# A six-layer local-attention transformer inside one program: a shorter inverse root, a bias folded into a weight tile, keys kept in a ring, and another order of steps

## The chip, the cores and the metric

The kernel runs on one core of one Trainium2 chip. The metric is the device time of one execution in microseconds (us). The program computes four layers one after another; the change touches one stage of the second layer.

## The reference, cut to what matters

The stage is a transformer of depth 6 over 8 blocks of 512 tokens and 128 features (4096 tokens in all; the inputs of the whole program are fp32).

```
for i in range(6):
    x = attn_layer(shift_tokens(x), Wqkv[i], q_scale[i], k_scale[i], Wo[i]) + x
    x = ffn_layer(shift_tokens(x), ln_g[i], ln_b[i], W1[i], b1[i], W2[i], b2[i]) + x

# attn_layer: 16 heads of 64; q = l2norm(q) * qs, k = l2norm(k) * ksc, both then rotated
#   (q * cos * scale + rotate_half(q) * sin * scale; k with 1/scale);
#   each window of 32 queries sees its own 32 keys and the 32 before them,
#   softmax of 8 * q.k under a mask, times v, then @ Wo
# l2norm(t) = t / max(||t||, 1e-12)
# ffn_layer: layer norm (eps 1e-5), hg = xn @ W1 + b1, a, gate = split(hg),
#   a * gelu(gate) @ W2 + b2, hidden width 341
```

## The kernel before

`l1_transformer` treats each block of 512 tokens as four tiles of 128. Even blocks use slot 0, odd blocks slot 1; a slot has its own tiles and four PSUM banks, two for its front program and two for its back program.

The front program of a tile (`FRONT`): `proj` projects queries (j = 0) and keys (j = 1) to 1024 columns each; `square` (ScalarE) squares and copies them; `norms` (VectorE) sums the squares of each head; `root` forms the inverse norm for 32 numbers per partition; `scale` multiplies by it; `rotate` multiplies by cosines on VectorE and by sines on GpSimd; `turn` transposes both terms on TensorE and adds them in PSUM; `q_ev` and `k_ev` copy the result to `qT` and `kT`; `v_mm` and `v_ev` (two each) form and copy the values `V` of the four windows.

The back program (`BACK`): `scores` puts the mask into PSUM with a product of `ident_bf` and adds the products of `qT` and `kT`; `lower` subtracts the maximum; `exp`; `p_turn` and `p_ev` transpose the weights into `PT`; `den` sums and inverts; `sum` multiplies `PT` with `V`; `norm`; `o_turn`, `o_ev`, `out`, `x_add`. After four tiles comes the feed-forward part (`FFN`): `f_mm` to `f_norm` shift and normalise, `hid`, `gate`, `hmul` form the hidden tile `H` in three chunks of 128, 128 and 85 rows, `f_out` multiplies with `W2` and adds the bias, `f_add` adds to x.

A matmul of fp32 operands appears in the trace as two matmuls, each with a weight load; so the 80 score products of a tile are 160 records, and the 64 value products 128. The `turn` and the transposes appear once each.

`kT` is a pair of tiles that change roles from one tile of 128 tokens to the next. The first window of a tile needs 32 keys out of the tile before and 32 out of its own, which are two products of 32 columns; the other three windows are one product of 64 columns each.

`inverse_root` works on integers first (a shift, a multiply and add that form the starting value) and then does three Newton steps of three operations. With the guard that its callers do ahead of it (`max` with 1e-24, or adding EPS), it is 13 operations on VectorE, nearly every one waiting for the one before.

Each engine works in the order in which its instructions are written. One list `order` serves all of them. `taken_by_readiness` writes it: it merges four programs (front and back of both slots), takes at each point the step that could start first by the lengths in `LENGTH` and the dependences in `needs`, and shifts that start by the bonus in `EAGER`. Weights are double buffered by layer; SP loads those of layer l once the blocks of layer l-2 are done.

Of the kernel before, what the change touches and what calls it, by code (L numbers as in the profile page):

```python
# [9 lines left out]
I32 = mybir.dt.int32  # L10
# [4 lines left out]
P = 128  # L15
# [838 lines left out]

def inverse_root(e, own, r, v, t):

    e.tensor_scalar(t.bitcast(I32), v.bitcast(I32), 1, None, ALU.logical_shift_right).then_inc(own.up())
    e.wait_ge(own.sem, own.n)
    e.tensor_scalar(r.bitcast(I32), t.bitcast(I32), -1.0, float(0x5F3759DF), ALU.mult, ALU.add).then_inc(own.up())
    e.tensor_scalar(v, v, -0.5, None, ALU.mult).then_inc(own.up())  # L860
    e.wait_ge(own.sem, own.n)
    for _ in range(3):
        e.tensor_tensor(t, r, r, ALU.mult).then_inc(own.up())
        e.wait_ge(own.sem, own.n)
        e.tensor_tensor(t, t, v, ALU.mult).then_inc(own.up())
        e.wait_ge(own.sem, own.n)
        e.scalar_tensor_tensor(r, t, 1.5, r, ALU.add, ALU.mult).then_inc(own.up())
        e.wait_ge(own.sem, own.n)


def window_mask(c, ctx, name):
# [15 lines left out]
    shift_mm=(("PE", 0.55),), shift_ev=(("ACT", 1.3),), proj=(("PE", 1.84),), square=(("ACT", 1.95),), norms=(("DVE", 1.2),),  # L887
    root=(("DVE", 2.8),), scale=(("DVE", 1.26),), rotate=(("DVE", 1.3), ("POOL", 2.8),), turn=(("PE", 1.78),), q_ev=(("ACT", 1.03),),
    k_ev=(("ACT", 1.03),), v_mm=(("PE", 0.95),), v_ev=(("ACT", 1.03),), scores=(("PE", 2.25),), lower=(("DVE", 2.5),), exp=(("ACT", 1.06),),
    p_turn=(("PE", 0.93),), p_ev=(("ACT", 1.03),), sum=(("PE", 1.48),), norm=(("DVE", 1.23),), o_turn=(("PE", 0.93),), o_ev=(("ACT", 1.03),),  # L890
    out=(("PE", 1.88),), x_add=(("DVE", 0.28),), f_mm=(("PE", 0.57),), f_ev=(("ACT", 1.3),), f_turn=(("PE", 0.57),), f_norm=(("DVE", 5.6),),
    n_turn=(("PE", 0.6),), n_ev=(("ACT", 0.78),), hid=(("PE", 1.84),), gate=(("ACT", 0.69),), hmul=(("DVE", 0.75),), f_out=(("PE", 5),),
    f_add=(("DVE", 0.69),), den=(("DVE", 1.55),),
)

EAGER = {
    "f_norm": -1, "out": 4.5, "root": -1.5, "norm": -1, "lower": -1, "q_ev": 1, ("norms", 0): -2.5, ("rotate", 0): -1, "f_turn": 8.5,
    "p_ev": -0.5, "o_ev": -0.5, ("square", 1): 0.5, "k_ev": 1, ("scale", 1): -1, ("v_ev", 1): -0.5, ("square", 0): 0.5, "x_add": -0.5,
}
# [11 lines left out]
def needs(name, it):  # L911

    n, j = name if isinstance(name, tuple) else (name, None)
    last = step_before(it)
    old = lambda *steps: [(s, last) for s in steps if last]
    here = lambda *steps: [(s, it) for s in steps]
    if n == "shift_mm":
        return dict(PE=([("f_add", (it[0] - 1, it[1]))] if it[0] else []) + [(("v_ev", 1), last + (TPS - 1,)) for _ in range(1) if last])
    if n == "proj":
        return dict(PE=here(("square", 0)) if j else old(("v_ev", 1)) if it[2] else [("shift_ev", it[:2])])  # L920
    if n == "square":
        return dict(ACT=here(("proj", j)) + old(("turn", j)))
    if n == "rotate":
        return dict(DVE=old(("turn", j)), POOL=here(("scale", j)))
    if n == "turn":
        return dict(PE=here(("rotate", j), "q_ev" if j else ("square", 1)))
    if n == "q_ev":
        return dict(ACT=here(("turn", 0)) + old("scores"))
    if n == "k_ev":
        return dict(ACT=here(("turn", 1)) + old("scores"))  # L930
    if n == "v_mm":
        return dict(PE=here(("v_ev", 0) if j else "k_ev"))
    if n == "v_ev":
        return dict(ACT=here(("v_mm", j)) + old("sum"))
    if n == "scores":
        return dict(PE=here(("v_ev", 1)) + (old("x_add") if it[2] else [("f_add", last[:2])] if last else []))
    if n == "f_mm":
        return dict(PE=[("x_add", it + (TPS - 1,))])
    if n == "hid":
        return dict(PE=here(("hmul", j - 1) if j else "n_ev"))  # L940
    chain = dict(shift_ev="shift_mm", norms=("square", j), scale=("square", j), gate=("hid", j), hmul=("gate", j), f_out=("hmul", 2))
    chain.update(zip(BACK[1:], BACK))
    chain.update(zip(FFN[1:6], FFN))
    chain.update(den="exp", p_ev="p_turn", f_add="f_out")
    return {e: here(chain[n]) if n in chain else [] for e, _ in LENGTH[n]}
# [26 lines left out]
def l1_transformer(c, ins, xn):  # L972
    DI = ins["L1_ffn_W2"].shape[1]
    rows = [P, P, DI - 2 * P]
    PAIRS, WINDOWS, WK = HEADS // 2, P // WIN, 2 * WIN
    with ExitStack() as ctx:
# [5 lines left out]
        wts = [dict(qkv=sb("qkv", [P, 3 * INNER]), wo=sb("wo", [P, 8, P]), w1=sb("w1", [P, 2 * DI]), w2=sb("w2", [P, 3, P]),  # L982
                    b1=sb("b1", [P, 2, 3]), b2=sb("b2", [1, P]), gb=sb("gb", [P, 2]), qs=sb("qs", [P, 2, HD]),
                    rot=sb("rot", [P, 4, TPS, HD])) for _ in range(2)]
        slots = [dict(bank=4 * s, xsT=sb("xsT", [P, WIN + SEQ]), raw=sb("raw", [P, 2, HEADS, HD]),
                      A=sb("A", [P, 2, HEADS, HD]), B=sb("B", [P, 2, HEADS, HD]), ss=sb("ss", [P, 2, HEADS]),
                      inv=sb("inv", [P, 2, HEADS]), tmp=sb("tmp", [P, 2, HEADS]),
                      V=sb("V", [P, WINDOWS, PAIRS, HD]), qT=sb("qT", [P, PAIRS, P]), kT=[sb("kT", [P, PAIRS, P]) for _ in range(2)],
                      E=sb("E", [P, PAIRS, 2, WK]), m=sb("m", [P, 2, PAIRS]), den=sb("den", [P, PAIRS, 2]),
                      PT=sb("PT", [P, PAIRS, P]), H=sb("H", [P, 3, SEQ]), st=sb("st", [P, TPS, 6]), mv=sb("mv", [P, TPS, 2]),  # L990
                      r=sb("r", [P, TPS]), var=sb("var", [P, TPS]), t=sb("t", [P, TPS])) for s in range(2)]
        for sl in slots:
            for kT in sl["kT"]:
                c.dve.memset(kT[:, :, :], 0.0)
            c.dve.memset(sl["xsT"][:, :], 0.0)
        c.barrier()

# [44 lines left out]
        def sp(e):  # L1042
            for l in range(DEPTH):
# [8 lines left out]
                for j, r in enumerate(rows):  # L1052
                    e.dma_start(w["w2"][0:r, j, :], src("W2")[j * P:j * P + r, :]).then_inc(s, 16)
                    for half in range(2):
                        e.dma_start(w["b1"][0:r, half, j:j + 1], src("b1")[half * DI + j * P:half * DI + j * P + r].rearrange("(p a) -> p a", a=1),
                                    allow_slow_non_contiguous=True).then_inc(s, 16)
                e.dma_start(w["b2"][:, :], row(src("b2"))).then_inc(s, 16)
                for j, n in enumerate(("ln_g", "ln_b")):
# [14 lines left out]
        def pe(e):  # L1073
            for name, it in order:
# [53 lines left out]
                elif name == "scores":  # L1128
                    e.wait_ge(v_ev, nth["v_ev", it + (1,)])
                    if t:  # L1130
# [5 lines left out]
                    for j in range(PAIRS):  # L1136
                        for par in range(2):
                            r = slice(64 * par, 64 * par + 64)
                            for q in range(0, P, WIN):
                                o = c.ps[q:q + WIN, bb + par, j * WK:(j + 1) * WK]  # L1140
                                if q:
                                    i = mm(c, o, qT[r, j, q:q + WIN], kT[t % 2][r, j, q - WIN:q + WIN], False, True)
                                else:

                                    mm(c, o[:, 0:WIN], qT[r, j, q:q + WIN], kT[1 - t % 2][r, j, P - WIN:], False, True)
                                    mm(c, o[:, WIN:], qT[r, j, q:q + WIN], kT[t % 2][r, j, 0:WIN], False, True)
                    i.then_inc(scored)
# [5 lines left out]
                elif name == "sum":  # L1153
                    e.wait_ge(p_there, nth["p_ev", it])
                    for j in range(PAIRS):
                        for par in range(2):
# [41 lines left out]
                elif name == "f_out":  # L1198
                    e.wait_ge(h_there, nth["hmul", it + (2,)])
                    H = sl["H"]  # L1200
                    for u in range(TPS):
                        o = c.ps[:, bb, u * P:(u + 1) * P]
                        for j, n in enumerate(rows):
                            mm(c, o, H[0:n, j, u * P:(u + 1) * P], w["w2"][0:n, j, :], j == 0, False)
                        i = mm(c, o, c.ones[0:1, :], w["b2"][:, :], False, True)
                    i.then_inc(f_out)

        def act(e):
            for name, it in order:
# [32 lines left out]
                elif name == "k_ev":  # L1242
                    e.wait_ge(turned, nth["turn", it + (1,)])
                    if before(it):
                        e.wait_ge(scored, nth["scores", before(it)])
                    e.activation(kT[t % 2][:, :, :], turned_view(bk), ACT.Copy).then_inc(qk_ev)
                elif name[0] == "v_ev":
# [38 lines left out]
        def dve(e):  # L1286
            for name, it in order:
# [22 lines left out]
                elif name == "root":  # L1310

                    both = lambda t_: t_[:, :, :].rearrange("p a h -> p (a h)")
                    e.wait_ge(own.sem, own.n)
                    e.tensor_scalar(both(ss), both(ss), 1e-24, None, ALU.max).then_inc(own.up())
                    e.wait_ge(own.sem, own.n)
                    inverse_root(e, own, both(inv), both(ss), both(tmp))
                    sl["root_own"] = own.n
# [33 lines left out]
                elif name == "f_norm":  # L1351
# [7 lines left out]
                    e.wait_ge(own.sem, own.n)  # L1359
                    e.tensor_scalar(var[:, :], mv[:, :, 1], EPS, None, ALU.add).then_inc(own.up())  # L1360
                    e.wait_ge(own.sem, own.n)
                    inverse_root(e, own, r[:, :], var[:, :], sl["t"][:, :])
                    for u in range(TPS):
# [942 lines left out]
```

## Time and profile before

| what | value |
|---|---|
| median of 3 runs | 11924.61 us (11922.07 to 11925.29) |
| the profiled execution | 11910.38 us, its span 11909.1 us |
| TensorE busy over the span | 9851.3 us |
| transformer stage | 2025 to 6730 us, 4705 us |
| tiles and blocks in it | 6 x 8 x 4 = 192 tiles, 48 blocks |
| granted TensorE clock in it | 0.98 |

The span is what the profile covers of the execution. Matmuls are pipelined, so that two neighbouring rows overlap; the start of one row to the start of the next is the time that the first takes up.

### The profile page before, as it was taken

How to read it: one execution, taken by the hardware profiler on the slowest of the kernel's cores; microseconds unless marked ns; L12 is line 12 of the kernel's file. 1: busy time of each engine (PE TensorE's matmuls, PEld its weight loads, DVE VectorE, ACT ScalarE, POOL GpSimd, SP SyncE). 2: the span in 40 equal slices, each digit the busy share in tenths (PEclk: the TensorE clock that was granted, in tenths of full speed). 3: DMA queues.
4: the chain of work that ended last, by engine and by line, in shares of the span. 5: the costliest groups of instructions: out<-in, count | busy, mean ns of one | idle time of the engine just before them, and what ended most of it. 6: DMA issues, size and time to landing. Idle time of an engine off the chain costs nothing. (4 is left out here: it accounts for less than half of the span.)

```text
span 11909.1 us, 246490 instructions
## 1 busy us (share of the span) xinstructions
PE 9851.3 (83%) x108631; PEld 6767.2 (57%) x108631; DVE 8671.5 (73%) x12405; ACT 4933.7 (41%) x9139; POOL 3965.6 (33%) x1555
## 2 busy tenths in 40 slices
PE   5654887999998989998989588888888887899846
PEld 3432233656666666665656377777777777444324
DVE  4567887777776767777767499999999998433353
ACT  4431323555555545555545244444444443111211
POOL 0000000222222222222222188888888886000000
PEclk8865887999999999999999799999999998999867
DMA  0000000000000000000000000000000001000000
GB/s 9 1 3 4 0 0 22 2 2 13 2 2 13 2 13 2 2 13 2 2 2 2 8 1 1 1 1 1 1 1 1 1 1 22 0 1 0 4 2 8
DMA packets 55231, 51.05 MB, mean 4 GB/s; under 512 B 26619, under 2 KB 50569, under 8 KB 53388
## 3 DMA queue, kind: packets, MB, share of 16 engines
q1 hardware_dynamic: 54156, 35.26, 1.1%
q8 instruction: 852, 13.96, 0.5%
q14 instruction: 223, 1.83, 0.1%
HBM read 33.13 MB, written 2.10 MB: 3 GB/s over the span
## 5 line engine op out<-in xcount | busy, mean ns | idle before, releaser
L1597 POOL TENSOR_TENSOR E<-K,X 128x2048 f32<-128x2048 f32 (+9 forms) x768 | 2722.6, 3577 | 677.0 <-DVE EV L1630 345.9
L1282 POOL TENSOR_TENSOR B<-raw,rot 128x512 f32<-128x512 f32 x768 | 1238.8, 1637 | 3418.6 <-DVE raw L1322 3418.6
L1581 ACT ACTIVATE E<-E 128x512 f32<-128x512 f32 (+63 forms) x4096 | 1355.0, 407 | 1683.7 <-DVE E L1621 1683.7
L1520 PE MATMUL ps<-ident,E 128*128 128x128 f32 (+15 forms) x10240 | 1377.5, 290 | 451.1 <-ACT E L1581 449.7
L108 PE MATMUL ps<-qkv,xsT 128*64 128x512 f32 (+1 forms) x4608 | 1482.4, 606 | 40.3 <-ACT V L1252 13.5
L1520 PEld LDWEIGHTS ps<-ident,E 128*128 128x128 f32 (+15 forms) x10240 | 1183.3, 138 | 553.7 <-ACT E L1581 511.1
L1621 DVE TENSOR_TENSOR E<-E,ps 128x2048 f32<-128x2048 f32 (+9 forms) x768 | 1315.1, 1712 | 6.5 <-POOL E L1597 6.5
L1630 DVE TENSOR_TENSOR EV<-E,ps 128x2048 f32<-128x2048 f32 (+9 forms) x768 | 1305.2, 1699 | 0.0
L1520 PE MATMUL ps<-ident,EV 128*128 128x128 f32 (+15 forms) x10240 | 1293.2, 279 | 0.0
L1520 PEld LDWEIGHTS ps<-ident,EV 128*128 128x128 f32 (+15 forms) x10240 | 1149.6, 134 | 31.6
L113 PE MATMUL ps<-ident,E 128*128 128x128 f32 x4352 | 647.0, 299 | 233.6 <-DVE E L424 198.9
L1114 PE MATMUL ps<-ident,A 128*128 128x128 f32 x3072 | 737.8, 284 | 78.2 <-issue 33.8
L108 PEld LDWEIGHTS ps<-qkv,xsT 128*64 128x64 f32 (+1 forms) x4608 | 450.3, 154 | 617.2 <-issue 528.9
L113 PEld LDWEIGHTS ps<-ident,E 128*128 128x128 f32 x4352 | 549.5, 155 | 380.5 <-DVE E L424 223.7
L1114 PE MATMUL ps<-ident,B 128*128 128x128 f32 x3072 | 731.7, 282 | 0.0
L1235 ACT ACTIVATE B<-ps 128x1024 f32<-128x1024 f32 x384 | 393.9, 1026 | 702.0 <-PE ps L108 700.7
L1879 DVE TENSOR_TENSOR h<-g,ps 128x512 f32<-128x512 f32 x256 | 176.1, 688 | 620.0 <-ACT g L1869 620.0
L1252 ACT ACTIVATE V<-ps 128x1024 f32<-128x1024 f32 x384 | 393.3, 1024 | 540.6 <-PE ps L108 540.6
L1322 DVE TENSOR_TENSOR raw<-raw,inv 128x1024 f32<-128x1024 f32 x384 | 604.0, 1573 | 17.3
L1309 DVE TENSOR_REDUCE ss<-B 128x16 f32<-128x1024 f32 x384 | 454.4, 1203 | 196.0 <-ACT B L1235 192.5
L1328 DVE TENSOR_TENSOR A<-raw,rot 128x1024 f32<-128x1024 f32 x384 | 581.3, 1514 | 2.8 <-issue 0.2
L1114 PEld LDWEIGHTS ps<-ident,A 128*128 128x128 f32 x3072 | 450.4, 147 | 166.7 <-issue 144.6
(392 smaller groups left out, 15831.0 us busy)
## 6 DMA issues: line engine op xcount, KB each, us to landing
qkv<-in_L_ffn_Wqkv SPq DMA_DIRECT2D x6, 1536.0 KB
wo<-in_L_ffn_Wo SPq DMA_DIRECT2D x6, 512.0 KB
rot<-in_rotary SPq DMA_DIRECT2D x24, 128.0 KB
wo<-in_L_attn_Wo SPq DMA_DIRECT2D x128, 4.0 KB
wd<-in_L_ffn_w_down SPq DMA_DIRECT2D x2, 1024.0 KB, 16.2
out<-x SPq DMA_DIRECT2D x1, 2048.0 KB
w<-in_L_ffn_W SPq DMA_DIRECT2D x6, 341.0 KB
taps<-in_L_attn_conv_w SPq DMA_DIRECT2D x2, 512.0 KB
```

Source lines behind the costliest of these rows:

```text
L108: return c.pe.matmul(out, lhsT, rhs, start=start, stop=stop, skip_group_check=True)
L113: return c.pe.transpose(out, in_, c.ident[0:k, 0:k])
L1114: i = e.matmul(c.ps[:, bk + h // 4, (h % 4) * P:(h % 4 + 1) * P], sl[term][:, j, 2 * h:2 * h + 2, :].rearrange("p a d -> p (a d)"), c.iden ...
L1282: i_ = e.tensor_tensor(sl["B"][:, j, :, o:o + 32], sl["raw"][:, j, :, i:i + 32], w["rot"][:, 2 + j, t, o:o + 32].unsqueeze(1).to_broadcast ...
L1309: e.tensor_reduce(ss[:, j, :], B[:, j, :, :], AX.X, ALU.add).then_inc(own.up())
L1322: e.tensor_tensor(raw[:, j, :, :], raw[:, j, :, :], inv[:, j, :].unsqueeze(2).to_broadcast([P, HEADS, HD]), ALU.mult).then_inc(unit)
L1328: e.tensor_tensor(A[:, j, :, :], raw[:, j, :, :], w["rot"][:, j, t, :].unsqueeze(1).to_broadcast([P, HEADS, HD]), ALU.mult).then_inc(cosines)
L1520: i = c.pe.matmul(c.ps[0:r, sl["bank"] + bank, q:q + P], by_key(buf, nk, n)[:, k, q:q + r], c.ident[:, :], start=k0 + k == 0 and q == 0, s ...
L1581: i = e.activation(E[:, k, 0:seen(k0 + k)], E[:, k, 0:seen(k0 + k)], ACT.Exp)
L1597: e.tensor_tensor(E, keys.unsqueeze(2).to_broadcast(shape), bound.unsqueeze(1).to_broadcast(shape), ALU.subtract).then_inc(differences)
L1621: e.tensor_tensor(E, E, c.ps[:, sl["bank"] + Q_BANK, 0:n].unsqueeze(1).to_broadcast([P, nk, n]), ALU.mult).then_inc(scaled)
L1630: e.tensor_tensor(by_query(Vs[it % VB], nk, n), by_query(Es[it % EB], nk, n), values.unsqueeze(2).to_broadcast([P, nk, n // HH, HH]), ALU. ...
```

## The change

`inverse_root` takes over the guard and multiplies by a constant in the same operation, forms the starting value in one operation, and does one step of three operations and one of four: nine in all. The constant `ROOT_BITS` and the others replace the classic ones. The bias `b2` is loaded as row 85 of the third chunk of `W2`, and row 85 of the third chunk of `H` stays 1.0 from a memset; the product with a row of ones goes. `kT` becomes one tile of 256 keys in which the tiles of 128 alternate; the window that crosses the edge of the ring reads its two parts with a negative step, so that each window is one product of 64 columns. `scores` waits for `k_ev` and no longer for the values; `sum` waits for the second `v_ev` as well. `LENGTH`, `EAGER` and `needs` change, and with them the order of the steps on every engine.

```diff
-def inverse_root(e, own, r, v, t):
-    e.tensor_scalar(t.bitcast(I32), v.bitcast(I32), 1, None, ALU.logical_shift_right).then_inc(own.up())
+ROOT_C, ROOT_F = 2.38924456, 1.0 / 0.703952253
+ROOT_G = -ROOT_F ** 2
+ROOT_SCALE = -((8.0 / 3.0) * ROOT_G ** 2 * ROOT_F) ** 2
+ROOT_BITS = float(0x5F1FFFF9 - (1 << 30))
+def inverse_root(e, own, r, v, t, x, op, guard):
+    e.tensor_scalar(v, x, guard, ROOT_SCALE, op, ALU.mult).then_inc(own.up())
     e.wait_ge(own.sem, own.n)
-    e.tensor_scalar(r.bitcast(I32), t.bitcast(I32), -1.0, float(0x5F3759DF), ALU.mult, ALU.add).then_inc(own.up())
-    e.tensor_scalar(v, v, -0.5, None, ALU.mult).then_inc(own.up())
+    e.tensor_scalar(r.bitcast(I32), v.bitcast(I32), -0.5, ROOT_BITS, ALU.mult, ALU.add).then_inc(own.up())
     e.wait_ge(own.sem, own.n)
-    for _ in range(3):
+    for last in (False, True):
         e.tensor_tensor(t, r, r, ALU.mult).then_inc(own.up())
         e.wait_ge(own.sem, own.n)
         e.tensor_tensor(t, t, v, ALU.mult).then_inc(own.up())
         e.wait_ge(own.sem, own.n)
-        e.scalar_tensor_tensor(r, t, 1.5, r, ALU.add, ALU.mult).then_inc(own.up())
+        if last:
+            e.scalar_tensor_tensor(t, t, -10.0 / 3.0 * ROOT_G, t, ALU.add, ALU.mult).then_inc(own.up())
+            e.wait_ge(own.sem, own.n)
+        e.scalar_tensor_tensor(r, t, 5.0 * ROOT_G ** 2 if last else ROOT_C, r, ALU.add, ALU.mult).then_inc(own.up())
         e.wait_ge(own.sem, own.n)
...
-    root=(("DVE", 2.8),), scale=(("DVE", 1.26),), rotate=(("DVE", 1.3), ("POOL", 2.8),), ...
-    ... v_mm=(("PE", 0.95),), ... scores=(("PE", 2.25),), ... f_norm=(("DVE", 5.6),), ... f_out=(("PE", 5),),
+    root=(("DVE", 1.95),), scale=(("DVE", 1.3),), rotate=(("DVE", 1.45), ("POOL", 3.1),), ...
+    ... v_mm=(("PE", 1.87),), ... scores=(("PE", 2.05),), ... f_norm=(("DVE", 4.8),), ... f_out=(("PE", 3.44),),
 EAGER = {
-    "f_norm": -1, "out": 4.5, "root": -1.5, "norm": -1, "lower": -1, "q_ev": 1, ("norms", 0): -2.5, ("rotate", 0): -1, "f_turn": 8.5,
-    "p_ev": -0.5, "o_ev": -0.5, ("square", 1): 0.5, "k_ev": 1, ("scale", 1): -1, ("v_ev", 1): -0.5, ("square", 0): 0.5, "x_add": -0.5,
+    "f_norm": -2, "out": 16.5, "root": -2, "norm": -1, "lower": -1, "q_ev": 1.5, ("norms", 0): -2.5, ("rotate", 0): -1.5, "o_ev": -0.5,
+    ("square", 1): 0.5, "k_ev": 1, ("scale", 1): -1, "x_add": -0.5, "shift_mm": 1, ("hmul", 0): 23.5,
 }
...
-        return dict(PE=here(("v_ev", 1)) + (old("x_add") if it[2] else [("f_add", last[:2])] if last else []))
+        return dict(PE=here("k_ev") + (old("x_add") if it[2] else [("f_add", last[:2])] if last else []))
+    if n == "sum":
+        return dict(PE=here("p_ev", ("v_ev", 1)))
...
+            c.dve.memset(sl["H"][64:P, 2, :], 1.0)
-                e.dma_start(w["b2"][:, :], row(src("b2"))).then_inc(s, 16)
+                e.dma_start(w["w2"][rows[2]:rows[2] + 1, 2, :], row(src("b2"))).then_inc(s, 16)
...
                 elif name == "scores":
-                    e.wait_ge(v_ev, nth["v_ev", it + (1,)])
+                    e.wait_ge(qk_ev, nth_qk["k_ev", it])
...
-                                if q:
-                                    i = mm(c, o, qT[r, j, q:q + WIN], kT[t % 2][r, j, q - WIN:q + WIN], False, True)
-                                else:
-                                    mm(c, o[:, 0:WIN], qT[r, j, q:q + WIN], kT[1 - t % 2][r, j, P - WIN:], False, True)
-                                    mm(c, o[:, WIN:], qT[r, j, q:q + WIN], kT[t % 2][r, j, 0:WIN], False, True)
+                                k0 = t % 2 * P + q - WIN
+                                keys = kT[r, j, k0:k0 + WK] if k0 >= 0 else kT[r, j, :].rearrange("p (a k) -> p a k", k=WIN)[:, 7::-7, :]
+                                i = mm(c, o if k0 >= 0 else o.rearrange("p (a k) -> p a k", k=WIN), qT[r, j, q:q + WIN], keys, False, True)
...
                 elif name == "sum":
                     e.wait_ge(p_there, nth["p_ev", it])
+                    e.wait_ge(v_ev, nth["v_ev", it + (1,)])
...
-                        for j, n in enumerate(rows):
-                            mm(c, o, H[0:n, j, u * P:(u + 1) * P], w["w2"][0:n, j, :], j == 0, False)
-                        i = mm(c, o, c.ones[0:1, :], w["b2"][:, :], False, True)
+                        for j, n in enumerate((P, P, rows[2] + 1)):
+                            i = mm(c, o, H[0:n, j, u * P:(u + 1) * P], w["w2"][0:n, j, :], j == 0, j == 2)
...
-                    e.activation(kT[t % 2][:, :, :], turned_view(bk), ACT.Copy).then_inc(qk_ev)
+                    e.activation(kT[:, :, t % 2 * P:(t % 2 + 1) * P], turned_view(bk), ACT.Copy).then_inc(qk_ev)
...
-                    e.tensor_scalar(both(ss), both(ss), 1e-24, None, ALU.max).then_inc(own.up())
-                    e.wait_ge(own.sem, own.n)
-                    inverse_root(e, own, both(inv), both(ss), both(tmp))
+                    inverse_root(e, own, both(inv), both(ss), both(tmp), both(ss), ALU.max, 1e-24)
...
-                    e.tensor_scalar(var[:, :], mv[:, :, 1], EPS, None, ALU.add).then_inc(own.up())
-                    e.wait_ge(own.sem, own.n)
-                    inverse_root(e, own, r[:, :], var[:, :], sl["t"][:, :])
+                    inverse_root(e, own, r[:, :], var[:, :], sl["t"][:, :], mv[:, :, 1], ALU.add, EPS)
```

## Rows read from the trace of the kernel before

**Rows 1.** The page, part 1: busy us and share of the span.

```profile
PE 9851.3 (83%) x108631; PEld 6767.2 (57%) x108631; DVE 8671.5 (73%) x12405; ACT 4933.7 (41%) x9139; POOL 3965.6 (33%) x1555
```

**Rows 2.** Windows: stretch, length, busy us by engine, granted clock, DMA.

```profile
2025.00:6730.00 4705.00, 4238.24 (x75450) 2849.02 (x75448) 3418.22 (x6223) 2432.41 (x2637) 1238.77 (x768) 0.98 0.02 5
...
4038.90:4040.50 1.60, 1.57 (x92) 1.40 (x92) 0.00 (x0) 0.00 (x0) 0.00 (x0) 0.50 0.03 10
4040.50:4042.40 1.90, 1.90 (x10) 1.90 (x11) 1.76 (x6) 0.00 (x0) 0.00 (x0) 0.53 0.00 0
```

**Rows 3.** Waits of TensorE in the stage: total us, times, longest us.

```profile
PE ps L108 <- issue: 208.6, 128, 4.9
PE ps L108 <- ACT V L1252: 40.5, 48, 1.1
...
PE ps L1114 <- issue: 33.8, 23, 1.6
PE ps L1114 <- POOL B L1282: 29.1, 14, 8.9
...
PE ps L1114 <- DVE A L1328: 11.1, 8, 1.6
...
PE ps L113 <- DVE xn L1350: 0.3, 1, 0.3
```

**Rows 4.** Groups by shape in the stage, TensorE: busy, mean ns, idle before.

```profile
L108 PE MATMUL ps<-kT,qT 64*32 64x64 f32 x18432 | 361.9, 227 | 92.3 <-issue 92.3
L108 PE MATMUL ps<-kT,qT 64*32 64x32 f32 x12288 | 347.2, 197 | 54.7 <-issue 54.7
L108 PE MATMUL ps<-V,PT 64*32 64x64 f32 x24576 | 299.6, 228 | 84.4 <-issue 58.6 <-ACT PT L1260 25.8
...
L108 PE MATMUL ps<-l1mask,ident_bf 128*128 128x512 bf16 x384 | 115.4, 382 | 29.5 <-ACT V L1252 27.0
```

**Rows 5.** Timeline of TensorE: stalls inside bursts, idle time in brackets.

```profile
2284.57 1.73 PE L108 MATMUL ps<-kT,qT 64*32 64x32 f32 x156
...
2288.38 1.16 PE L108 MATMUL ps<-V,PT 64*32 64x64 f32 x96 [1.72 <-issue]
...
3094.80 1.65 PE L108 MATMUL ps<-kT,qT 64*32 64x32 f32 x144
3097.82 0.35 PE L108 MATMUL ps<-kT,qT 64*32 64x64 f32 x16 [1.37 <-issue]
...
6573.12 0.92 PE L108 MATMUL ps<-V,PT 64*32 64x64 f32 x44 [2.25 <-issue]
```

**Rows 6.** Timeline of TensorE: one column group of f_out.

```profile
3006.61 0.93 PE L108 MATMUL ps<-w,H 128*128 128x128 f32 x6
3007.48 0.48 PE L108 MATMUL ps<-b,ones 1*128 1x128 f32 x2
3007.89 0.94 PE L108 MATMUL ps<-w,H 128*128 128x128 f32 x6
```

**Rows 7.** Timeline of TensorE, 3086 to 3117 us: start, length, operation, count.

```profile
3086.67 1.79 PE L108 MATMUL ps<-kT,qT 64*32 64x32 f32 x160
3088.39 3.85 PE L108 MATMUL ps<-qkv,xsT 128*128 128x512 f32 x12
...
3114.97 1.48 PE L108 MATMUL ps<-V,PT 64*32 64x64 f32 x128
3116.39 1.94 PE L108 MATMUL ps<-qkv,xsT 128*64 128x512 f32 x8
```

**Rows 8.** Timeline of VectorE: first and following operation of both roots.

```profile
3998.59 0.17 DVE L1360 TENSOR_SCALAR var<-mv 128x4 f32<-128x4 f32 x1
...
4001.05 1.37 DVE L1364 TENSOR_SCALAR E<-ps,mv,r 128x128 f32<-128x128 f32 x4
...
4012.80 0.17 DVE L1314 TENSOR_SCALAR ss<-ss 128x32 f32<-128x32 f32 x1
...
4015.61 1.22 DVE L1322 TENSOR_TENSOR raw<-raw,inv 128x1024 f32<-128x1024 f32 x1
```

More of the change, by code:

```diff
@@ L887 @@
     shift_mm=(("PE", 0.55),), shift_ev=(("ACT", 1.3),), proj=(("PE", 1.84),), square=(("ACT", 1.95),), norms=(("DVE", 1.2),),
-    root=(("DVE", 2.8),), scale=(("DVE", 1.26),), rotate=(("DVE", 1.3), ("POOL", 2.8),), turn=(("PE", 1.78),), q_ev=(("ACT", 1.03),),
-    k_ev=(("ACT", 1.03),), v_mm=(("PE", 0.95),), v_ev=(("ACT", 1.03),), scores=(("PE", 2.25),), lower=(("DVE", 2.5),), exp=(("ACT", 1.06),),
+    root=(("DVE", 1.95),), scale=(("DVE", 1.3),), rotate=(("DVE", 1.45), ("POOL", 3.1),), turn=(("PE", 1.78),), q_ev=(("ACT", 1.03),),
+    k_ev=(("ACT", 1.03),), v_mm=(("PE", 1.87),), v_ev=(("ACT", 1.03),), scores=(("PE", 2.05),), lower=(("DVE", 2.5),), exp=(("ACT", 1.06),),
     p_turn=(("PE", 0.93),), p_ev=(("ACT", 1.03),), sum=(("PE", 1.48),), norm=(("DVE", 1.23),), o_turn=(("PE", 0.93),), o_ev=(("ACT", 1.03),),
-    out=(("PE", 1.88),), x_add=(("DVE", 0.28),), f_mm=(("PE", 0.57),), f_ev=(("ACT", 1.3),), f_turn=(("PE", 0.57),), f_norm=(("DVE", 5.6),),
-    n_turn=(("PE", 0.6),), n_ev=(("ACT", 0.78),), hid=(("PE", 1.84),), gate=(("ACT", 0.69),), hmul=(("DVE", 0.75),), f_out=(("PE", 5),),
+    out=(("PE", 1.88),), x_add=(("DVE", 0.28),), f_mm=(("PE", 0.57),), f_ev=(("ACT", 1.3),), f_turn=(("PE", 0.57),), f_norm=(("DVE", 4.8),),
+    n_turn=(("PE", 0.6),), n_ev=(("ACT", 0.78),), hid=(("PE", 1.84),), gate=(("ACT", 0.69),), hmul=(("DVE", 0.75),), f_out=(("PE", 3.44),),
     f_add=(("DVE", 0.69),), den=(("DVE", 1.55),),
@@ L974, in l1_transformer @@
     rows = [P, P, DI - 2 * P]
+    assert 64 <= rows[2] < P
     PAIRS, WINDOWS, WK = HEADS // 2, P // WIN, 2 * WIN
@@ L982, in l1_transformer @@
         wts = [dict(qkv=sb("qkv", [P, 3 * INNER]), wo=sb("wo", [P, 8, P]), w1=sb("w1", [P, 2 * DI]), w2=sb("w2", [P, 3, P]),
-                    b1=sb("b1", [P, 2, 3]), b2=sb("b2", [1, P]), gb=sb("gb", [P, 2]), qs=sb("qs", [P, 2, HD]),
+                    b1=sb("b1", [P, 2, 3]), gb=sb("gb", [P, 2]), qs=sb("qs", [P, 2, HD]),
                     rot=sb("rot", [P, 4, TPS, HD])) for _ in range(2)]
@@ L987, in l1_transformer @@
                       inv=sb("inv", [P, 2, HEADS]), tmp=sb("tmp", [P, 2, HEADS]),
-                      V=sb("V", [P, WINDOWS, PAIRS, HD]), qT=sb("qT", [P, PAIRS, P]), kT=[sb("kT", [P, PAIRS, P]) for _ in range(2)],
+                      V=sb("V", [P, WINDOWS, PAIRS, HD]), qT=sb("qT", [P, PAIRS, P]), kT=sb("kT", [P, PAIRS, 2 * P]),
                       E=sb("E", [P, PAIRS, 2, WK]), m=sb("m", [P, 2, PAIRS]), den=sb("den", [P, PAIRS, 2]),
@@ L992, in l1_transformer @@
         for sl in slots:
-            for kT in sl["kT"]:
-                c.dve.memset(kT[:, :, :], 0.0)
+            c.dve.memset(sl["kT"][:, :, :], 0.0)
             c.dve.memset(sl["xsT"][:, :], 0.0)
+            c.dve.memset(sl["H"][64:P, 2, :], 1.0)
         c.barrier()
```

## The prediction

> **What bounds the kernel now.** I read the page first. TensorE is the busiest engine over the span, 9851.3 of 11909.1 us [rows 1]. The change touches only the transformer, so I then cut that stage out by windows: it lasts from 2025 to 6730 us, 4705 us, and in it TensorE works 4238 us (90%), VectorE 3418 us, ScalarE 2432 us and GpSimd 1239 us [rows 2]. VectorE has 1287 us of slack here. Two blocks of the batch (two slots), each with a front and a back program, keep TensorE fed. So what counts is TensorE's own work plus its 467 us of idle time. I then took the waits of TensorE. "Issue", with no releaser that the profile shows, holds 208.6 us in the plain matmuls and another 33.8 us in the paired turns; waits on ScalarE, VectorE and GpSimd add to some 215 us, in thirteen kinds, the largest 40.5 us (values copied out) and the smallest 0.3 us [rows 3].
>
> Last I asked where the 208.6 us sit. Of them 92.3 and 54.7 us stand before score products (kT, qT) and 58.6 us before value products (V, PT) [rows 4]. These are bursts of very short matmuls. Reading the timeline of the whole stage: 23 times a scores burst of 160 is followed at once by a sum burst of 128, and these joint bursts stall every time, 78.5 us in all, 3.4 us each; the first and the last of them stand in [rows 5], with a stall of 1.72 us in the one and of 2.25 us near the end of the other. 169 scores bursts stand alone and stall 124 us in all, 0.73 us each (one of 1.37 us in [rows 5]; 96 of them stall by less than 0.3 us). 169 sum bursts stand alone and stall 3 us in all. So 160 short matmuls are often too many in a row and 128 hardly ever.
>
> **The change part by part.**
>
> Bias as a row of W2. For each of four column groups of a block f_out loses its product with K = 1, which the chip runs as two matmuls. It starts at 3007.48 and the next one at 3007.89, so 0.41 us [rows 6]. 4 x 48 blocks x 0.41 = 79 us of TensorE. The last W2 product has 86 rows in place of 85; The six matmuls of a group, two of them with 85 rows, take 0.87 us together [rows 6]; I see no reason for a price of one more row and take 0. Load count and queue positions on SP stay; two extra memsets in the setup cost VectorE under 1 us, once.
>
> Keys in a ring. Per tile and pair of heads 5 products become 4, as recorded 160 matmuls become 128, with the same number of streamed columns (64 x 32 columns twice becomes one of 64). A scores burst without a stall takes 3086.67 to 3088.39 = 1.72 us; the sum burst, 128 matmuls of exactly the new form (64x32 weights, 64 columns), 3114.97 to 3116.39 = 1.42 us [rows 7]. Saved: 0.30 x 192 tiles = 58 us. In every second tile 32 of the 128 read their two windows backwards through the ring, a pattern no row shows. If each costs as much as two did, those tiles save nothing: 29 us. Below that only if a reversed read is slower than two products; I know no reason. I take 58. The cost follows the count of matmuls: 10.8 ns each at 160, 11.1 ns each at 128, at equal columns. The Trainium skill (TensorE: Matmul & The Clock Gate, "Step-by-step: what each phase is for") says that throughput goes purely by the number of columns fed; by it this edit would save 0 us and not 58, and the rows here speak against it.
>
> Shorter bursts. From 160 to 128 in a lone burst and from 288 to 256 in a joint one. Stalls of 0.73 us at 160 and 3.4 us at 288 give a slope of 0.021 us for each further matmul, so 32 fewer save 0.67 us. 192 x 0.67 = 129 us, of which lone bursts can't give more than their 124. Bounds: 0 (if the stall is not a matter of length) and 150. Many lone stalls are small or zero, so the slope overstates them; I take 90. The Trainium skill (Runtime: NRT & Kernel Launch, "Instruction fetch mechanics") says that instructions come in blocks of 16 KiB and that fetching them is hidden behind issue. At 64 bytes each, 128 matmuls and their weight loads fill one such block by that page; its claim that fetching is hidden would leave these stalls another cause and the saving at 0, and the stalls in the rows speak against "hidden".
>
> Clock after a stall. Behind a joint stall TensorE ran 3.5 us at 0.50 and 0.53 of the granted clock, its 1.2 GHz level [rows 2]. A burst of 92 took 1.57 us there and not 1.02, ten transposes lost another 1 us: 1.6 us a time, 37 us for 23. Bounds 0 and 37; I take 10.
>
> Scores wait for the keys, not for the values. The mask matmul ahead of scores waits 27.0 us for V [rows 4]; that goes. Sum takes the wait over, but behind scores, lower, exp, p_turn and p_ev, some 8 us later by LENGTH, so it is paid only if v_mm is put late. Queued behind a waiting sum is the other slot's TensorE work. Bounds 0 and 27; I take 15.
>
> The root. It loses 4 of 13 operations. From 4012.80 to 4015.61 it takes 2.81 us now, the chained steps 0.227 us apart; nine of them make 2.07 us, 0.74 less for each of 192 tiles. In f_norm 3998.59 to 4001.05 is 2.46 us, steps of 0.197, 0.69 less for each of 48 blocks [rows 8]. VectorE saves 142 + 33 = 175 us. Its slack of 1287 us means that this work is not on the bound; the cover is TensorE's queue. What reaches the end is part of the turn's waits for rotated queries and keys, 29.1 (GpSimd) and 11.1 us (VectorE) [rows 3]. Bounds 0 and 40; I take 10. Were VectorE the bound, all 175 would count.
>
> The new order. LENGTH is brought up to date (v_mm was planned at 0.95 and is now 1.87; its rows give 1.87) and EAGER is changed, so all four engines run another interleaving. No row prices that. Its bounds are half of the 215 us of waits on other engines won, or as much lost: -100 to +100. I take 0.
>
> Sum: 79 + 58 + 90 + 10 + 15 + 10 = 262 us. The profiled execution took 11910.4, so 11648; the median of the runs lies 14.2 above it: 11662, rounded to 11660.
>
> **The rivals.**
>
> Stalls stay (D). The stall comes at a rate of instructions and not from a burst's length: 79 + 58 + 25 = 162, 11763. For it: 96 of the 169 lone bursts hardly stall at the same 160, so length alone is not the cause. Against it: sum bursts of 128 do not.
>
> Columns set the price (C), and stalls stay: 79 + 25 = 104, 11821. Against it, the equal price per matmul in [rows 7].
>
> The order gets much better (E). 137 of work, 200 of stalls, 100 of waits: 437, 11488. For it: an estimate that was wrong by a half for a step of 2 x 1.9 us a tile is put right. Against it: most periods show the same few waits of 1 to 2 us, so the old order was already close.
>
> The order joins the bursts (B), the case that ends slower. Scores may now run before v_mm, and whatever stood between the scores of one slot and the sum of the other may move. A joint run of 256 costs by the slope 2.7 us and 1.6 of clock, 4.3. The remaining gains, some 162 us and the 206 of stalls counted anew, are eaten when 86 of 192 tiles are joined (now 23). At 130 joined, 44 x 4.3 = 189 us slower: 12110. For it, that each one stalls; against it, that f_mm, turns and projections are usually ready to stand between.
>
> No change. Other waits grow by just what the work gives up, from 467 idle to over 600 us. Against it: four programs and no engine but TensorE above 75%.
>
> **How the numbers follow.** The forecast (11580 to 11740) has 48%, D 20%, E 17%, C 8%, B 4%, no change 3%. The range 11520 to 11800 takes in forecast and D, and most of E; outside lie B, no change, C and the far part of E, under 2 in 10. 0.2% is 24 us, about what a measurement here can tell from none. Faster: 48 + 20 + 17 + 8 = 93%; same 3%; slower 4%.
>
> **What would show it.** In the profile after: TensorE 137 us less busy in the stage (near 4095) and idle time near 350; scores bursts of x128 that last 1.42 us, in both halves of the ring; no b, ones rows; the issue wait of 208.6 down to some 115; the root 2.07 us; the wait of the mask on V gone. Wrong if: reversed products take longer, the issue wait stays or grows, more than 23 joint bursts appear, or a wait of sum on V or of hid on H takes the place of what went.

## The result, and the profile after

The changed kernel takes 11330.39 us (median of 4 runs, 11326.59 to 11331.21), the kernel before 11924.74 in the same comparison: ratio 0.9501, interval 0.9485 to 0.9518, so 594 us or 5% faster. The forecast was 11660, with a range from 11520 to 11800. The sign was right, and more than half of the gain was not foreseen. (The profiled executions, 11910.38 and 11331.21 us, differ by 579 us; the windows below are cut from them.)

The page of the changed kernel, part 1 (busy us and share of the span, 11330.0 us, by engine):

```profile
PE 9579.3 (85%) x102103; PEld 6588.8 (58%) x102103; DVE 8495.8 (75%) x11445; ACT 4935.2 (44%) x9139; POOL 3979.5 (35%) x1555
```

The stage by windows (length; busy us of TensorE, weight loads, VectorE, ScalarE, GpSimd; granted clock; DMA share, GB/s), first the kernel before, cut from its first matmul at 2023 us so that both stages are taken alike, then the changed kernel:

```profile
2023.00:6728.00 4705.00, 4239.86 (x75456) 2850.59 (x75456) 3417.78 (x6229) 2432.83 (x2637) 1238.77 (x768) 0.98 0.02 6
```

```profile
2032.00:6154.00 4122.00, 3965.96 (x68928) 2672.79 (x68928) 3239.88 (x5269) 2434.98 (x2637) 1253.18 (x768) 1.00 0.02 6
```

The stage is 583 us shorter, so practically all of the gain is here. TensorE works 274 us less and idles 156 us in place of 465. It is busy 96% of the stage, and the granted clock has gone from 0.98 to 1.00. VectorE works 178 us less, which is what was worked out from the operations of the root (175).

The waits of TensorE in the stage (total us, times, longest us):

```profile
PE ps L108 <- ACT kT L1259: 50.6, 73, 1.5
PE ps L113 <- DMA rot<-in_rotary: 27.2, 1, 27.2
PE ps L113 <- ACT V L1265: 18.6, 40, 0.7
PE ps L108 <- issue: 18.3, 28, 3.0
PE ps L1129 <- issue: 17.9, 33, 2.8
PE ps L108 <- ACT PT L1273: 15.0, 47, 2.0
PE ps L108 <- DVE H L1382: 11.9, 28, 1.6
PE ps L1129 <- POOL B L1295: 8.5, 1, 8.5
```

Against [rows 3]: issue in the plain matmuls was 208.6 us and is 18.3, in the turns 33.8 and now 17.9 (all issue waits together 242 and 37). The waits on other engines, without the one DMA at the start of the stage, were some 215 and are 116. The largest of them is now that of the mask and of v_mm for kT.

The "issue" of the turns needs a second look, since the turn waits for both terms, the one of VectorE and the one of GpSimd. A turn of the kernel before, and the GpSimd operation ahead of it:

```profile
2391.75 2.33 POOL L1282 TENSOR_TENSOR B<-raw,rot 128x512 f32<-128x512 f32 x1
...
2394.17 0.30 PE L1114 MATMUL ps<-ident,A 128*128 128x128 f32 x1 [1.64 <-issue]
```

The wait ends 0.10 us after the GpSimd operation, and so do all 23 that make up the 33.8 us, just as the waits of the turn that the profile does put down to GpSimd. By chance that would be rare: of the 3072 matmuls of this term in the stage only 40 start at that distance. So these are waits on `rotate` and not stalls. With the changed kernel it is 28 of 33 such waits, 15.9 of the 17.9 us. The stalls proper of the kernel before are the 208.6 us of the plain matmuls.

The groups by shape show how scores and sum have become alike (busy, mean ns, idle before):

```profile
L108 PE MATMUL ps<-V,PT 64*32 64x64 f32 x24576 | 290.9, 225 | 6.7 <-issue 5.6 <-ACT V L1265 0.7
L108 PE MATMUL ps<-kT,qT 64*32 64x64 f32 x24576 | 288.7, 225 | 12.4 <-issue 12.4
...
L108 PE MATMUL ps<-l1mask,ident_bf 128*128 128x512 bf16 x384 | 114.7, 380 | 37.7 <-ACT kT L1259 37.7
```

In [rows 4] the score products idled 147 us on issue, the value products 58.6. The mask's wait of 27.0 us for V is gone, and one of 37.7 us for kT stands there. The timeline shows three pieces of TensorE's work in the changed kernel, a scores burst, the sum burst after it, and f_out (start, length, operation, count):

```profile
4046.68 0.60 PE L108 MATMUL ps<-l1mask,ident_bf 128*128 128x512 bf16 x2 [1.50 <-ACT kT L1259]
4047.22 1.49 PE L108 MATMUL ps<-kT,qT 64*32 64x64 f32 x128
4048.63 1.94 PE L108 MATMUL ps<-qkv,xsT 128*64 128x512 f32 x8
4050.50 1.21 PE L108 MATMUL ps<-V,PT 64*32 64x64 f32 x100
```

```profile
3089.47 2.84 PE L108 MATMUL ps<-w,H 128*128 128x128 f32 x24
3092.24 1.94 PE L108 MATMUL ps<-qkv,xsT 128*64 128x512 f32 x8
```

The scores burst takes 4047.22 to 4048.63 = 1.41 us, as forecast (1.42). Between it and the sum now stands a v_mm: in the whole stage no scores burst touches a sum burst. f_out takes 3089.47 to 3092.24 = 2.77 us where it took 4 x 1.28 = 5.12 (the 1.28 from [rows 6]); that is 2.35 us less and not 1.64.

The root in VectorE's timeline, first operation and the one that follows the root:

```profile
6069.57 0.17 DVE L866 TENSOR_SCALAR ss<-ss 128x32 f32<-128x32 f32 x1
...
6071.64 1.23 DVE L1333 TENSOR_TENSOR raw<-raw,inv 128x1024 f32<-128x1024 f32 x1
```

2.07 us, as worked out from [rows 8].

### The profile page after: what moved, and what is told of

The parts are those of the page before. It is cut to its first block and busy times, and to the rows that moved or that the text cites. A ratio compares the mean times of both kernels' runs of the same rounds, so it can differ in the third digit from the quotient of the medians.

```text
span 11330.0 us, 232666 instructions
## 1 busy us (share of the span) xinstructions
PE 9579.3 (85%) x102103; PEld 6588.8 (58%) x102103; DVE 8495.8 (75%) x11445; ACT 4935.2 (44%) x9139; POOL 3979.5 (35%) x1555
## 5 line engine op out<-in xcount | busy, mean ns | idle before, releaser
L1129 PE MATMUL ps<-ident,A 128*128 128x128 f32 x3072 | 700.6, 275 | 27.1 <-issue 17.0
L1129 PE MATMUL ps<-ident,B 128*128 128x128 f32 x3072 | 693.0, 273 | 0.9 <-issue 0.9
L1333 DVE TENSOR_TENSOR raw<-raw,inv 128x1024 f32<-128x1024 f32 x384 | 561.8, 1463 | 18.1 <-DVE inv L878 0.9
L1878 ACT ACTIVATE g<-ps 128x512 f32<-128x512 f32 x256 | 152.8, 597 | 836.6 <-PE ps L108 836.6
```

The costliest lines, as they stand in the source:

```text
L1129: i = e.matmul(c.ps[:, bk + h // 4, (h % 4) * P:(h % 4 + 1) * P], sl[term][:, j, 2 * h:2 * h + 2, :].rearrange("p a d -> p (a d)"), c.iden ...
L1333: e.tensor_tensor(raw[:, j, :, :], raw[:, j, :, :], inv[:, j, :].unsqueeze(2).to_broadcast([P, HEADS, HD]), ALU.mult).then_inc(unit)
```

## The experiments

Two theories stood against each other at first. 'Length': stalls come because a burst is long, so the ring alone ends most of them. 'Order': stalls and waits come from how the steps stand next to each other. All times are medians; gains are against the kernel before of the same runs (11913 to 11917 us) unless said otherwise.

**The ring alone, order of before.**

```diff
+                                k0 = t % 2 * P + q - WIN
+                                keys = kT[r, j, k0:k0 + WK] if k0 >= 0 else ...[:, 7::-7, :]
# bias, root, waits, LENGTH and EAGER as before
```

> The kernel before with the key ring alone (four products of 64 columns per window group, 128 short matmuls a tile in place of 160); order of all steps, waits, bias and root as before. Theory 'length' (a burst stalls because it is long, so 128 in place of 160 ends most stalls by itself): 58 us of work and at least 100 us of stalls, so about 11750 to 11770; the issue waits before kT, qT and V, PT, 206 us before, fall below 100. Theory 'order' (bursts stall because the order puts them close together): work 58 us, stalls fall by some 40 us only, so about 11820; issue waits 150 or more.

Measured: 11756.74 us, ratio 0.9867 (0.9853 to 0.9882), 156 us faster.

```profile
PE ps L1113 <- issue: 88.4, 59, 2.4
PE ps L108 <- issue: 77.3, 47, 5.2
```

The time is that of 'length', and the issue waits before scores and value products fell to 77 us, as it said. In the timeline lone scores bursts stall 26 us (124 before), joint ones 52 us (78.5). But issue waits in the turns went from 33.8 to 88.4. Most of these are no stalls: 46 of the 59, 70.3 us of the 88.4, end 0.10 us after a GpSimd operation, and the turn's waits that are put down to GpSimd grew as well, from 29.1 to 39.3. What TensorE no longer lost in its bursts it in part spent waiting for `rotate`. So the issue waits as a whole fell by 74 us only (242 to 168), those of the plain matmuls by 131. TensorE worked 102 us less, 58 of it for fewer matmuls; the rest goes with a granted clock of 0.99 in place of 0.98.

**All the work cut, order of before.**

```diff
# ring, bias as a row of W2, root of nine operations
# scores wait for ("v_ev", 1), LENGTH and EAGER as before
```

> Ring, bias row and short root together, but waits, LENGTH and EAGER as before, so the order of the steps is that of before. Theory 'length': some 11630 to 11670, most of the gain of stalls is there already, and what is left to 11330 is the waits on other engines. Theory 'order': 11720 to 11760, idle time of TensorE in the stage still near 400 us of 467, granted clock still 0.98.

Measured: 11613.29 us, ratio 0.9749 (0.9735 to 0.9764), 299 us faster. The rows of its stage and of its largest waits:

```profile
2043.00:6429.00 4386.00, 4011.20 (x68928) 2664.94 (x68928) 3246.06 (x5269) 2437.01 (x2637) 1171.28 (x768) 0.99 0.02 6
```

```profile
PE ps L108 <- issue: 89.6, 60, 4.6
PE ps L113 <- ACT E L1261: 51.5, 46, 1.1
PE ps L108 <- ACT V L1257: 40.5, 48, 1.1
PE ps L108 <- DVE H L1374: 40.3, 24, 1.7
PE ps L1122 <- POOL B L1287: 36.9, 19, 8.2
PE ps L108 <- ACT PT L1265: 35.0, 49, 1.1
```

The time lies 17 us below the range of 'length' and far from that of 'order'. TensorE idles 375 us. The issue waits are 110 us, and the waits on other engines have grown from 215 to 254; that the order was made for the longer work is the likely reason, not a shown one. This run is nearly what the forecast described, since it took the new order at 0: 247 us of its 262 (all but the 15 for the moved wait) stand against the 299 measured.

**The new order, work of before.**

```diff
# scores wait for k_ev, sum for the second v_ev; LENGTH and EAGER of after
# bias product, 160 score matmuls a tile, root of 13 operations as before
```

> The counterpart: bias product, 160 score matmuls and root of 13 operations as before, but scores wait for the keys, and LENGTH and EAGER are those of after, so the order of the steps is that of after. Theory 'order': the stalls are mostly gone (issue below 70 us in the stage), clock 0.99 or more, time 11480 to 11560. Theory 'length': the lone bursts of 160 stall as before (0.7 us each, over 120 us), time 11650 or more.

Measured: 11628.24 us, ratio 0.9759 (0.9743 to 0.9775), 284 us faster. The time falls between the two theories, somewhat nearer to 'length'. The issue waits fell to 115 us by order alone ('order' wanted below 70, 'length' over 120 of lone bursts); the clock rose to 0.99. Waits on other engines fell to 113. Work (299) and order (284) add up to 583 of the 594 us, so they hardly overlap. All 192 scores bursts stand alone here, and with the same 160 matmuls they stall 50 us in all, 0.26 us each, where lone ones in the old order stalled 0.73 each. So a stall depends on what stands around a burst as well as on its length.

**The changed kernel without the ring.**

```diff
-                                i = mm(c, o ..., qT[r, j, q:q + WIN], keys, False, True)   # 4 products a window group
+                                ... two kT tiles and five products, as before
```

> The changed kernel with the ring alone undone: 160 score matmuls a tile in two kT tiles, all else and the order as after. Theory 'order': 58 us of work and little stall, 11390 to 11410. Theory 'length': 58 us of work and 120 us of stalls with their clock, 11500 or more.

Measured: 11480.08 us, ratio 0.9635 (0.962 to 0.9649). That is between the two theories, and 150 us slower than the changed kernel: the ring is worth about the same in the new order as the 156 us in the old one. The issue waits are 105 us with bursts of 160 and 37 with bursts of 128.

**Which part of the order.** Four runs take one ingredient each.

> The kernel before with the two waits and their planner entries alone: scores wait for the keys and sum for the values; LENGTH and EAGER of before, work of before. The order is planned anew, so it moves. The order as a whole was worth some 284 us. Theory 'wait' (freeing scores is the main part): 11700 or less. Theory 'plan' (the lengths and bonuses are the main part): within 60 us of 11912.

> The changed kernel with the move of the waits undone: scores wait for the values again, in the program and in the planner; LENGTH and EAGER of after, all the work cut. Theory 'wait': most of the 284 us is lost, 11550 or more. Theory 'plan': 11330 to 11430. A third way: the bonuses fit only the order with the moved wait, so that it is as bad as the old order or worse, 11600 or more.

> The changed kernel with EAGER of before. Theory 'bonuses': out at 16.5 and the first hmul at 23.5 carry the order, 11530 or more. Theory 'lengths and waits': 11330 to 11430.

> The changed kernel with LENGTH of before (v_mm at 0.95, f_out at 5, root at 2.8). Theory 'lengths' (v_mm planned at half its time misleads the planner): 11500 or more. Theory 'waits and bonuses': 11330 to 11430.

```diff
# waits only, on the kernel before
-        return dict(PE=here(("v_ev", 1)) + ...)       # needs("scores")
+        return dict(PE=here("k_ev") + ...)
# sum waits for the second v_ev; both also in the program
# the other three: the changed kernel with the old waits, the old EAGER, the old LENGTH
```

```
kernel                               median us    ratio (interval)
before                               11917
waits only                           11916        0.9999 (0.9990 to 1.0009)
all work, old order                  11613        0.9749 (0.9735 to 0.9764)
after, but old waits                 11553        0.9691 (0.9677 to 0.9706)
after, but old EAGER                 11568        0.9704 (0.9690 to 0.9719)
after, but old LENGTH                11745        0.9851 (0.9836 to 0.9866)
after                                11330        0.9501 (0.9485 to 0.9518)
```

Each of the three removals came out as the theory said that names the removed part as the main one (11550 or more, met by 3 us, 11530 or more, 11500 or more). They can't all be the main part, so no single-cause theory holds. Moving the waits alone gives nothing, as 'plan' had it. Taking one of the three back costs 223, 238 and 414 us out of the 283 that the new order is worth; with LENGTH taken back the kernel is 131 us slower than in the order of before. So the parts are coupled. New lengths alone and new bonuses alone were not run, nor other bonuses with the old waits: whether only these values work together, or any set chosen for its order would, stays open. Nor does a run single out one of the lengths, such as that of v_mm. What the waits of TensorE show for the kernel with the old LENGTH:

```profile
PE ps L108 <- issue: 74.3, 63, 2.3
PE ps L108 <- ACT kT L1254: 66.9, 70, 1.1
PE ps L108 <- DVE H L1377: 66.5, 69, 1.9
PE ps L108 <- ACT PT L1268: 56.2, 61, 1.1
```

Many short waits on all engines, 375 us in all where the changed kernel has 143, its start included.

**Does a long burst stall in the new order too?** Each score product is issued twice, so the kernel's scores are doubled.

```diff
-                                i = mm(c, o ..., qT[r, j, q:q + WIN], keys, False, True)
+                                for _ in range(2):
+                                    i = mm(c, o ..., qT[r, j, q:q + WIN], keys, False, True)
```

> The changed kernel with each score product issued twice (a burst of 256 short matmuls a tile in place of 128), so the scores are doubled; order and waits as after. Work alone: 192 x 1.42 = 273 us, to some 11605. Theory 'burst' (TensorE stalls when too many short matmuls come in a row, whatever the order): the joint bursts of 256 of the ring run in the old order stalled 2.2 us each, so 192 x 2.2 = 420 us and the clock behind them on top, 12000 or more. If stalls belong to the old order and not to the burst: 11600 to 11650.

Measured: 12048.34 us, ratio 1.0113 (1.0098 to 1.0128), 718 us slower than the changed kernel. The stage, the group of score products and one burst of it:

```profile
2042.00:6879.00 4837.00, 4435.56 (x93504) 3107.39 (x93504) 3250.88 (x5269) 2430.26 (x2637) 1248.59 (x768) 0.98 0.02 6
```

```profile
L108 PE MATMUL ps<-kT,qT 64*32 64x64 f32 x49152 | 710.7, 222 | 274.3 <-issue 274.2
```

```profile
4011.82 3.38 PE L108 MATMUL ps<-kT,qT 64*32 64x64 f32 x254
4017.02 0.27 PE L108 MATMUL ps<-kT,qT 64*32 64x64 f32 x2 [1.82 <-issue]
```

The burst theory holds: with the order unchanged the issue waits go from 37 to 312 us, 275 more, or 1.4 us a burst. TensorE is busy 470 us longer, of which 273 are the added matmuls at their earlier price. Of the other 197 us the larger part lies in the score products themselves: their group went from 288.7 to 710.7 us, 149 more than 273 would explain. The burst shown runs 254 matmuls in 3.38 us, 13 ns each and not 11, at a granted clock of 1.00 (its window stands in the last section). So a slower clock is not what lengthens it; whether that is the length of the burst or the same product twice in a row, no run tells. The 48 us that TensorE is busy longer elsewhere go with the clock of 0.98: by this estimate 0.17 us for each us of stall.

**Bursts set apart in the old order.**

```diff
+def apart(order):
+    # where scores and sum are neighbours on TensorE, put the second one
+    # behind the next TensorE step of another kind, if nothing between depends on it
```

> All the work cut in the old order (11613 us), with one edit of the order: where scores and sum stand next to each other on TensorE (52 places) the second is put behind the next step of another kind that allows it. Theory 'burst': stalls fall from 108 us to below 50 and the clock comes back to nearly 1.00, about 90 us gained, against some 50 us of new waits of the steps that were put off: 11550 to 11590. If closeness doesn't matter: 11650 or more, since only the new waits stay.

Measured: 11596.21 us, ratio 0.9734 (0.9720 to 0.9749), 17 us faster than the same work in the old order.

```profile
2032.00:6415.00 4383.00, 4010.53 (x68928) 2657.70 (x68928) 3254.46 (x5269) 2440.19 (x2637) 1175.07 (x768) 1.00 0.02 6
```

```profile
PE ps L113 <- ACT E L1287: 53.1, 47, 1.7
...
PE ps L1148 <- POOL B L1313: 39.0, 21, 8.2
...
PE ps L113 <- DVE E L1374: 32.9, 27, 1.4
PE ps L108 <- issue: 31.4, 38, 1.5
PE ps L1148 <- ACT qT L1272: 30.4, 24, 1.3
```

The issue waits fell from 110 to 50 us, as expected, and the waits on other engines rose from 254 to 311, as expected too. The granted clock of the stage rose from 0.99 to 1.00, but TensorE's work stayed at 4011 us, so nothing came back from it, and the total missed the expected 11550 to 11590 by 6 us. Spacing alone is thus worth little. The new order is low in both, 37 us of issue waits and 116 of waits on other engines.

**Bias alone, root alone.**

```diff
# bias: f_out
-                        i = mm(c, o, c.ones[0:1, :], w["b2"][:, :], False, True)
+                        for j, n in enumerate((P, P, rows[2] + 1)): ...
# root, in a kernel of its own: inverse_root with nine operations
```

> The kernel before with the bias as a row of W2 alone, order of before. By the prediction's term 79 us: 11838. The ring run leaves 143 us for bias and root together (11757 to 11613). If the product with one row also slows the one behind it, 110 us: 11805.

> The kernel before with the root of nine operations alone, order of before. Prediction's term 10 us: 11905. If VectorE's latency reaches TensorE more than that: 40 to 60 us, 11860. Were VectorE the bound, 175 us: 11740.

Bias: 11795.95 us, ratio 0.9901 (0.9887 to 0.9916), 117 us faster, a little past the case in which the product with one row slows its neighbours too (11805). Root: 11871.00 us, ratio 0.9966 (0.9955 to 0.9977), 42 us faster, in the range of the middle case and far from the 175 of a VectorE that is the bound. Ring, bias and root alone add up to 315 us, together they gave 299. In the root run VectorE works 180 us less, TensorE's issue waits fall by 37 us (242 to 206) and its work by 10. The waits of its turns, which were 33.8 (issue), 29.1, 11.1 and 4.1 (qT) in the kernel before:

```profile
PE ps L1122 <- ACT qT L1249: 22.3, 18, 1.3
PE ps L1122 <- POOL B L1290: 19.3, 8, 8.1
...
PE ps L1122 <- issue: 2.9, 8, 0.7
```

The wait on VectorE's A is gone. All waits of the turns together fall from 78 to 44.5 us, 34 less; with the 10 us of work that is the whole gain of the stage (4705 to 4661 us).

## Why the prediction was wrong

**The new order: the step that failed.** The prediction took the new order at 0, with bounds of -100 to +100 from "half of the 215 us of waits on other engines won" (they come in fourteen kinds, not thirteen). It is worth 283 us with the work cut (11613 to 11330) and 284 without, and with that most of the 332 us that the forecast missed. Against the same work in the old order, the waits on other engines fall from 254 to 116 us, the issue waits from 110 to 37, and TensorE's work by 45 us. Two errors lie in it. The bound counted only half of one kind of idle time, while an order acts on all of it, stalls and clock too. And the 215 us were taken as a fixed stock: with the work cut they rise to 254, so the order had more to win. Which places of the new order win it was not settled. Rival E comes nearest, 437 of the 594. It sized both kinds of idle time well: 200 us of stalls (measured: 205 fewer issue waits) and 100 of waits on others (99 fewer). What it missed is TensorE's own work, 274 us less and not 137. Its reason, v_mm's wrong length put right, is part of the new lengths, but no run shows it as the cause.

**Bias: mechanism right, term too small.** 79 us was forecast, 117 measured. The two matmuls of the product with one row took 0.41 us, and that went; but the six others of a column group fell from 0.87 to 0.69 us too. 2.35 x 48 = 113 us. The hint was in [rows 6]: 0.87 us for six matmuls is 0.145 each, where sixteen of the same shape in `out` take 2389.44 to 2391.33 = 1.89 us, 0.118 each:

```profile
2389.44 2.05 PE L108 MATMUL ps<-wo,PT 128*128 128x128 f32 x16
2391.33 0.27 PE L113 MATMUL ps<-ident,xn 128*128 128x128 f32 x1
```

The Trainium skill (TensorEngine Tiling (Array Packing), "Key Properties") says that changing the tiling mode drains TensorE. Whether a product of one row between products of 85 and 128 rows is such a change, no row here shows, and no run separates a drain from the rest.

**Ring: right in sum, in part by luck.** 58 for work and 90 for stalls, 148; measured 156 in the old order and 150 in the new. The 58 hold: a burst is 1.41 us in some 4 of 5 tiles while half of the tiles read backwards, so the reversed reads cost nothing that shows. The price goes with the number of matmuls, not with the columns, against the page that was weighed. The stalls before plain matmuls fell by 131 us in the old order, as the unshaved slope had it (129) and more than the 90 that were taken; waits on `rotate` grew in their place, so that TensorE's idle time fell by 66 us only (465 to 399). Some 44 us of TensorE's work beyond the 58, with the clock at 0.99, made up for it, and these the forecast had not put here. Length alone does not set the stall, as rival D argued from the 96 bursts that hardly stall: in the new order 160 matmuls stall 0.26 us.

**Clock: right in kind, too small.** 10 us was taken out of 0 to 37. Of the 274 us that TensorE works less, 58 are score matmuls and 113 f_out, so some 100 us are left, with the clock from 0.98 to 1.00. The bound of 37 counted the 23 joint bursts alone. But in the kernel before the clock is down to 0.50 behind stalls of lone bursts as well, and behind plain waits on VectorE, here one of each:

```profile
2563.09 0.32 PE L108 MATMUL ps<-kT,qT 64*32 64x32 f32 x9 [2.28 <-issue]
```

```profile
2564.40:2567.70 3.30, 3.30 (x18) 3.30 (x17) 1.51 (x2) 1.50 (x3) 0.00 (x0) 0.50 0.02 5
```

```profile
2260.33 1.92 PE L108 MATMUL ps<-E,w 128*128 128x512 f32 x2 [1.69 <-DVE H L1373]
```

```profile
2260.60:2263.90 3.30, 3.30 (x6) 0.77 (x5) 2.92 (x14) 0.00 (x0) 0.00 (x0) 0.50 0.00 0
```

Not every stall does it: behind that of 1.37 us at 3097.82 [rows 5] the clock stays at 1.00. (The sign to look for, TensorE at 4095 us, was a slip: 4238 less 137 is 4101. Measured were 3966.)

**Scores wait for the keys: wrong as a term of its own.** 15 us was forecast; alone it gives 0 (11916 against 11917). As part of the new order it is worth 223.

**Root: mechanism right, term too small.** 10 us was forecast, through the turn's waits, and 42 measured. VectorE was not the bound (175 would have gone). The waits named, 29.1 and 11.1 us, did shrink, to 19.3 and 0, though 18 us of them came back as waits on qT. The forecast left out the 33.8 us that the profile calls issue and that end with GpSimd's part of `rotate`, which can start only after the root: they are nearly gone, 2.9. Its bound of 40 was thus drawn from half of the stock of 78.

**The chances.** The forecast's own case had 48%, and the time fell below its lower bound and below the time of every rival. The range left out what lay beyond E because the order had been given bounds that the rows did not support.

## What to carry to other kernels

When an order written by a planner changes, price it by the whole idle time of the bound engine, stalls and lost clock included, and not by a part of one list of waits; here 465 us of idle time were on offer and 309 were taken. Try a new order even when no work is cut: here it was worth 284 us without the cuts and 283 with them, on top of the 299 of the cuts. Update the planner as a whole: half an update (waits and bonuses without lengths) was worse than none. When a wait is put down to issue, look at which engine ended just before it: the 33.8 us in the turns were waits on GpSimd. Count instructions as well as columns (160 matmuls took 1.72 us, 128 with the same columns 1.42), and look at what a very small matmul does to its neighbours, and at how many short ones come in a row.

## What the runs showed of the hardware

Bursts of 128 and 160 matmuls with 64x32 weights run at 11 ns each where TensorE doesn't stall; the doubled one of 256 ran at 13 ns. In the stalls inside them the profile shows no releaser. In the new order, with other work between all bursts, issue waits were 37 us a stage with 128 in a burst, 105 with 160 and 312 with 256; before score products alone they were 12, 55 and 274. What TensorE lacks in these stalls was not settled. In the run of doubled scores DMA moved 5 GB/s during the burst at 4012 us and nothing during the stall behind it:

```profile
4012.00:4015.20 3.20, 3.20 (x254) 3.09 (x245) 2.19 (x6) 0.15 (x1) 0.68 (x1) 1.00 0.02 5
4015.20:4017.00 1.80, 0.00 (x0) 0.00 (x0) 0.00 (x0) 0.00 (x0) 1.80 (x2) 1.00 0.00 0
```

In the kernel before, at 4036 to 4038.9 us, where TensorE mostly stood still (busy 0.55 of 2.90 us), DMA moved 6 GB/s.

A product with a single row made the six matmuls beside it 26% slower (0.69 to 0.87 us). A read that steps backwards over two windows of 32 columns cost no more than one forwards: half of the tiles have such reads, and in the changed kernel some 4 in 5 of all scores bursts take the same 1.41 us. A turn's wait that the profile calls issue ended 0.10 us after a GpSimd operation in 23 of 23 cases of the kernel before.
